# Local attention of two layers: quarter-array scores, sums out of the exponential, division before turning, four unrolled batches

**Profiler page.** How to read it: one execution, slowest core, us unless ns; L and a number is a source line. 1 busy time by engine, 2 the same in 40 slices (tenths; PEclk the granted TensorE clock), 3 DMA queues, 4 the chain that set the end, 5 groups by cost and what they waited for, 6 DMA issues and landing times. The chain is left out here.

```text
span 2711.9 us, 44296 instructions
## 1 busy us (share of the span) xinstructions
PE 2234.9 (82%) x12012; PEld 1421.4 (52%) x12012; DVE 2003.6 (74%) x5078; ACT 1294.4 (48%) x2291; POOL 952.1 (35%) x744
## 2 busy tenths in 40 slices
PE   7968787769999975999985877887876888888877
PEld 3322232247777733777743646564632556565633
DVE  4558888658888855888848878777735878787844
ACT  4234553436666631444444554545453635454544
POOL 0059999520000033444424352525200515252400
PEclk9879999969999986999997999899997989898999
DMA  1022222221211035222010000000000000000000
GB/s 57 2 94 93 93 93 94 93 65 32 63 32 63 1 110 180 48 49 54 23 59 9 1 0 0 0 0 0 0 24 8 1 1 0 0 0 0 0 0 31
DMA packets 40583, 100.21 MB, mean 37 GB/s; under 512 B 4072, under 2 KB 13056, under 8 KB 39488
## 3 DMA queue, kind: packets, MB, share of 16 engines
q1 hardware_dynamic: 40416, 98.28, 11.4%
HBM read 82.67 MB, written 16.12 MB: 36 GB/s over the span
## 5 line engine op out<-in xcount | busy, mean ns | idle before, releaser
L572 DVE TENSOR_TENSOR_SCAN ms_st<-ms_ring,ms_inp 128x1024 f32<-128x1024 f32 x128 | 289.4, 2283 | 49.0 <-POOL ms_inp L539 34.7
L607 PE MATMUL ms_p_y<-ms_st,k_consts 128*128 128x512 f32 x512 | 260.0, 636 | 76.7 <-DVE ms_st L572 76.5
L539 POOL TENSOR_TENSOR ms_inp<-ms_w,ms_Bb 128x1024 f32<-128x1024 f32 x128 | 296.3, 2367 | 8.6 <-DVE ms_st L572 8.6
L1856 POOL TENSOR_TENSOR at_oT<-at_oT 128x512 f32<-128x512 f32 x128 | 164.7, 1287 | 337.3 <-DVE at_oT L1726 337.2
L1680 ACT ACTIVATE at_ss<-at_ms,at_nmx 128x128 f32<-128x128 f32 x512 | 169.1, 391 | 226.0 <-DVE at_nmx L1788 225.9
L835 ACT ACTIVATE mo_hid<-mo_p_up,b_gw 128x512 f32<-128x512 f32 x256 | 169.3, 692 | 133.5 <-PE mo_p_up L82 132.8
L1842 POOL TENSOR_TENSOR at_lns<-at_q,d_dc 128x512 f32<-128x512 f32 x128 | 136.5, 1069 | 261.4 <-PE at_bank L1571 258.6
L82 PE MATMUL at_bank<-at_sh_hi,d_qk_w_hi 128*128 128x512 f32 x256 | 142.8, 558 | 94.6 <-DVE at_sh_lo L75 84.0
L607 PEld LDWEIGHTS ms_p_y<-ms_st,k_consts 128*128 128x128 f32 x512 | 92.0, 196 | 244.0 <-DVE ms_st L572 169.2
L506 ACT ACTIVATE ms_ring<-a_delta 128x1024 f32<-128x1024 f32 x128 | 131.5, 1028 | 184.1 <-DVE ms_st L572 175.0
L1319 ACT ACTIVATE ba_pT<-ba_p_t 128x512 f32<-128x512 f32 x240 | 133.0, 595 | 163.2 <-PE ba_p_t L1203 161.3
(11 more groups left out here) (242 smaller groups left out, 5378.3 us busy)
## 6 DMA issues: line engine op xcount, KB each, us to landing
ms_Bb<-B_scratch SPq DMA_DIRECT2D x16, 2048.0 KB
mo_wb<-w_scratch SPq DMA_DIRECT2D x8, 2048.0 KB
qk_scratch<-rq_hi SPq DMA_DIRECT2D x32, 256.0 KB, 4.4
c_kst<-qk_scratch SPq DMA_DIRECT2D x16, 416.0 KB
c_qx<-qk_scratch SPq DMA_DIRECT2D x64, 104.0 KB
bw_w_full<-in_W SPq DMA_DIRECT2D x2, 2048.0 KB
qk_scratch<-rq_lo SPq DMA_DIRECT2D x16, 256.0 KB, 4.5
k_x<-in_xT SPq DMA_DIRECT2D x1, 2048.0 KB, 8.7
```

Source lines behind the costliest of these rows:

```text
L539: nc.gpsimd.tensor_tensor(inp[:, at % NI, :], w[:, c, :], Bb[:, q % 2, i, :], ALU.mult).then_inc(inp_done, 1)
L572: nc.vector.tensor_tensor_scan(st[:, at % NT, :], ring[place(b, k) % ND][:, :], inp[:, at % NI, :], 0.0, ALU.mult, ALU.add).then_inc(st_do ...
L607: last = nc.tensor.matmul(p_y[:, c, a, :], ident, st[:, at % NT, a * TILE:(a + 1) * TILE], start=False, stop=n == NS - 1)
L1856: nc.gpsimd.tensor_tensor(tsum[:, n % 4, :], turned[:, n % 2, 0, :], turned[:, n % 2, 1, :], ALU.add).then_inc(sum_done, 1)
```

**Timings so far.**

| | us |
|---|---|
| median of the runs | 2709.51 |
| the profiled execution, its own time | 2713.57 |
| its span | 2711.9 |
| busy in the span: PE, DVE, ACT, POOL | 2234.9, 2003.6, 1294.4, 952.1 |
| mean granted clock of PE | 0.921 |
| first layer's attention: first and last batch begin to end | 1449.2 to 1968.0 |
| second layer's attention | 2096 to 2610 |
| first batch, from its first instruction on DVE to that of the second batch | 129.1 |

**Computes.**

```python
def _layer(x, wqkv, qs, ksc, wo, ...):
    h = shift_token(x)
    q, k, v = jnp.split(h @ wqkv, 3, axis=-1)          # to heads
    q = l2norm(q) * qs
    k = l2norm(k) * ksc                                # t / clip(norm(t), 1e-12)
    q, k = rotary_xpos(q, k)                           # t*cos*scale + rotate_half(t)*sin*scale
    o = local_attention(q, k, v)
    x = x + o @ wo
    ...
def local_attention(q, k, v):
    bq = q.reshape(b, h, w, WINDOW, d) * QK_SCALE
    ...
    bk, bv = (look_around(bk), look_around(bv))        # the window before and the own one
    sim = jnp.einsum('bhwid,bhwjd->bhwij', bq, bk)
    mask = (i < j) | (i > j + WINDOW) | (j == -1)
    attn = jax.nn.softmax(jnp.where(mask, -max, sim), axis=-1)
    return jnp.einsum('bhwij,bhwjd->bhwid', attn, bv).reshape(b, h, n, d)
```

**Modification.** The rotation stage: queries are no longer normalised. Their squares are summed per head by four matmuls of 32 columns for each half of the tokens, the inverse norm is turned to lie along the queries' partitions, and it enters as the scale of the exponential (and times the negated maximum as its bias). Keys are normalised as before, without the bound by DVE (a constant is added ahead of the logarithm); DVE scales all keys, POOL only adds. Units alternate between q and k. The attention stage: one matmul of 64 rows by 64 columns of the array for each head and window of queries, four such to a 128-row tile of two heads; the exponential's accumulator gives the sum; POOL divides the probabilities ahead of turning; they are turned by plain matmuls against the identity, 64 columns each; values are the stationary operand of 64 columns, so the output needs no turning. The shifted copy of v is made by DMA. The loops over batches and tiles are unrolled, and the next batch's v is projected, and its inputs split, during the end of a batch's attention.

```diff
-                nc.vector.memset(v[:, :, :], 1.0).then_inc(init, 1)
-                nc.vector.memset(v_mid[:, :, :], 1.0).then_inc(init, 1)
+                nc.vector.memset(v_mid[0:WIN, 0, :], 1.0).then_inc(init, 1)
...
-                    nc.vector.tensor_scalar(ss[:, n % 2, :], bank[4 + n % 2][:, :], TINY, None, ALU.max).then_inc(ss_done, 1)
...
-                        nc.vector.tensor_copy(v_mid[WIN:P, t, :], v[0:WIN, t, :]).then_inc(mid_done, 1)
...
+                        sp.dma_start(v_mid[WIN:P, t0:t0 + 4, :], v[0:WIN, t0:t0 + 4, :]).then_inc(mid_in[j], 16)
+                        sp.dma_start(v_mid[0:WIN, t0 + 1:t1 + 1, :], v[WIN:P, t0:t1, :]).then_inc(mid_in[j], 16)
...
-                with nc.vector.Fori(0, NB) as b:
...
-VF = HF * (DF + 1)
+VF = HF * DF
...
+                def squares_k(u):
...
+                    nc.tensor.matmul(bank[4 + ku % 2][:, :], blocks, sqk[:, ku % 2, :], start=True, stop=True).then_inc(kss_mm, 1)
+                def squares_q(b, j):
...
                     for r in range(4):
+                        last = nc.tensor.matmul(bank[6][32 * r:32 * r + 32, :], zsel, sqq[:, r, :], start=True, stop=True)
+                    last.then_inc(qn_mm, 1)
+                def turn_norms(b, j):
...
+                    for i in range(4):
+                        last = nc.tensor.matmul(bank[7][:, i * HF:(i + 1) * HF], qn[:, 1, i * QT:(i + 1) * QT], sel8,
+                                                start=True, stop=True)
+                    last.then_inc(qt_mm, 1)
+                def scores(H):
+                    b = H // NH2
+                    i, hf = slot(H)
...
+                    for rr in range(2):
+                        r = 2 * hf + rr
+                        for z in range(2):
+                            rows = slice(z * WIN, (z + 1) * WIN)
+                            for e in range(2):
+                                c0 = i * QT + e * WIN
+                                last = nc.tensor.matmul(bank[2 * hf + z][e * WIN:(e + 1) * WIN, rr * KW:(rr + 1) * KW],
+                                                        q[rows, r, c0:c0 + WIN], k[rows, r, c0:c0 + KW], start=True, stop=True)
+                    last.then_inc(s_done, 1)
+                def turn(H):
+                    b = H // NH2
+                    i, hf = slot(H)
...
+                    for p in range(2):
...
+                        for c in (2 * p, 2 * p + 1):
+                            last = turn_block(bank[4 + hf], c, pr[:, H % RP, c, :])
+                    last.then_inc(t_done, 1)
+                def turn_block(to, c, block):
+                    for cc in range(2):
+                        last = nc.tensor.matmul(to[cc * WIN:(cc + 1) * WIN, c * QT:(c + 1) * QT],
+                                                block[:, cc * WIN:(cc + 1) * WIN], ident, start=True, stop=True)
+                    return last
+                def values(H):
+                    g, b = H // 2, H // NH2
+                    i, hf = slot(H)
...
+                    for rr in range(2):
+                        r = 2 * hf + rr
+                        for e in range(2):
+                            for z in range(2):
+                                hd, c0 = 2 * r + z, (2 * rr + z) * QT + e * WIN
+                                last = nc.tensor.matmul(
+                                    bank[6 + g % 2][z * WIN:(z + 1) * WIN, r * QT + e * WIN:r * QT + (e + 1) * WIN],
+                                    (v if e else v_mid)[:, i, hd * DF:(hd + 1) * DF], prT[:, hf, c0:c0 + WIN],
+                                    start=True, stop=True)
+                    last.then_inc(av_done, 1)
...
+                for b in range(NB):
+                    if b == 0:
+                        for t in range(NI):
+                            value_product(b, t)
+                    project(NU * b)
                     for n in range(NU):
                         if n + 1 < NU:
+                            project(NU * b + n + 1)
+                        if n % 2 == 1:
+                            squares_k(NU * b + n)
+                        if n == 8:
+                            squares_q(b, 0)
+                        if n == 12:
+                            turn_norms(b, 0)
+                    squares_q(b, 1)
+                    h0 = NH2 * b
+                    scores(h0)
+                    scores(h0 + 1)
+                    turn_norms(b, 1)
+                    for H in range(h0, h0 + NH2):
+                        if H + 2 < h0 + NH2:
+                            scores(H + 2)
+                        turn(H)
+                        if H > h0:
+                            values(H - 1)
+                    if b + 1 < NB:
+                        output(b, 0)
+                        value_product(b + 1, 0)
+                        values(h0 + NH2 - 1)
+                        for t in range(1, 6):
+                            value_product(b + 1, t)
+                        output(b, 1)
+                        for t in range(6, NI):
+                            value_product(b + 1, t)
+                    else:
+                        values(h0 + NH2 - 1)
+                        output(b, 0)
+                        output(b, 1)
 
...
+                def exponential(H, c):
+                    i, hf = slot(H)
...
+                    nc.scalar.activation(pr[:, H % RP, c, :], ms[:, H % 2, c, :], ACT.Exp, bias=nb[:, H % 2, c:c + 1],
+                                         scale=rnq[:, i, 4 * hf + c:4 * hf + c + 1], accum_out=den[:, H % 2, c:c + 1]
+                                         ).then_inc(exp_done, 1)
...
+                for b in range(NB):
+                    h0 = NH2 * b
+                    inverse_norm_q(b, 1)
+                    for c in range(4):
+                        exponential(h0, c)
+                    for H in range(h0, h0 + NH2):
+                        for c in range(4):
+                            if H + 1 < h0 + NH2:
+                                exponential(H + 1, c)
+                            if c == 1 and H % 2 == 1 and H - h0 >= 3:
+                                leave_out(H // 2 - 1)
+                        if H % 2 == 0:
+                            evacuate(H)
+                    if b + 1 < NB:
+                        leave_values(b + 1, 0)
+                        leave_out(NI * b + NI - 1)
+                        for t in range(1, NI):
+                            leave_values(b + 1, t)
+                    else:
+                        leave_out(NI * b + NI - 1)
 
...
+                def scale(ku):
+                    b = ku // NK
+                    u = 2 * ku + 1
+                    j, z, r = unit(u)
...
+                    nc.vector.scalar_tensor_tensor(out=k[:, r, WIN + j * TILE:WIN + (j + 1) * TILE], in0=rn[:, ku % 2, :],
+                                                   scalar=NORM_CAP, in1=tsum[:, ku % 4, :], op0=ALU.min, op1=ALU.mult
+                                                   ).then_inc(k_done, 1)
+                def maximum(H, c):
+                    i, hf = slot(H)
...
+                    z, rr = c % 2, c // 2
+                    nc.vector.tensor_tensor_reduce(ms[:, H % 2, c, :], bank[2 * hf + z][:, rr * KW:(rr + 1) * KW],
+                                                   masks[:, 0 if i == 0 else 1, :], 1.0, -3e38, ALU.add, ALU.max,
+                                                   mx[:, H % 2, c:c + 1]).then_inc(max_done, 1)
+                def bias(H):
+                    i, hf = slot(H)
...
+                    nc.vector.scalar_tensor_tensor(out=nb[:, H % 2, :], in0=mx[:, H % 2, :], scalar=-1.0,
+                                                   in1=rnq[:, i, 4 * hf:4 * hf + 4], op0=ALU.mult, op1=ALU.mult
+                                                   ).then_inc(bias_done, 1)
+                def inverse_sum(H, p):
...
+                    nc.vector.reciprocal(rs[:, H % 2, 2 * p:2 * p + 2], den[:, H % 2, 2 * p:2 * p + 2]).then_inc(rs_done, 1)
...
+                for b in range(NB):
+                    u0, h0 = NU * b, NH2 * b
+                    rotate(u0)
                     for n in range(NU):
                         if n + 1 < NU:
+                            rotate(u0 + n + 1)
+                        if n == 13:
+                            leave_norms(b, 0)
+                        if n % 2 == 1 and n > 1:
+                            scale((u0 + n) // 2 - 1)
+                    scale((u0 + NU) // 2 - 1)
+                    for H in (h0, h0 + 1):
+                        for c in range(4):
+                            maximum(H, c)
+                        bias(H)
+                    leave_norms(b, 1)
+                    inverse_sum(h0, 0)
+                    inverse_sum(h0, 1)
+                    for H in range(h0, h0 + NH2):
+                        if H + 2 < h0 + NH2:
+                            for c in range(4):
+                                maximum(H + 2, c)
```

(161 more changed lines are left out.)

370 lines of the change are left out of this document (161 added, 209 removed).

**Effect.** New time over old: 0.8872, so faster.

The changed kernel takes 2404.18 us (median of 4 runs, 2400.47 to 2406.6) where the kernel before takes 2710.57 us (4 runs): 306 us less, a ratio of 0.8872 with a 95% interval of 0.8841 to 0.8902.

A forecast was written before the change was run, and what follows sets the result against it. DVE was taken to set the pace, PE close behind. Rotation 9, tiles 12 and values, tail and loop turn 8 make 29 us for each of 8 batches, 232 us; 222 us off 2709.5 predicts 2488 us, between 2410 and 2590.

The forecast's parts named there:

- DVE as the limit with PE close behind: Where the change acts: DVE busy 43.2 of 47.5 us in the rotation stage, 51.0 of 59.1 us in the tile stage.
- narrow matmuls overlap: PE in the tiles: 48 matmuls instead of 28, but four of 128x32 started every 0.22 us, four full ones took 1.15 us.
- The warning that they run one after another: Quarters and halves each near 0.25 us: PE over 10 us a tile, about 2765 us in all; slower given 0.04.
- the tile's landing point: Tile stage: from 7.4 us a tile, DVE and ACT both land near 5.7 us, giving 12 us a batch.
- the gaps between stages: Values (11.7 us), tail and loop turn (10.8 us) of a batch are partly filled with each other, giving 8 us.
- The rotation: Rotation stage: DVE loses the bound, 10.8 us a batch; PE loses half its square sums, about level with DVE; 9 us taken.
- The allowance: Whole kernel: 222 us taken off instead of 232; shorter fills and lost memsets set against pipeline starts that could not be priced.

**Why the prediction fell short of the gain.**

**The main cause of the 306 us** is the work taken off DVE. In the kernel before, DVE was the pace in the tile stage, busy 50.5 of 58.1 us in a batch, at 7.02 us a tile in the first layer and 6.76 us in the second. The division of the outputs took 4.1 us of a tile in 16 instructions on 64 partitions (8 reciprocals, 8 products). Taking only the 8 reciprocals away made the tile 5.57 us and the whole kernel 80 us shorter, so that stream did set the pace. The change divides the probabilities in 4 instructions of 128x256 on another engine and adds only small ones to DVE; the pitch fell to 4.77 us, where ACT is the pace, 37.0 of 37.5 us busy. Without the reciprocals DVE already waited 0.58 us a tile for PE, so the last part of the way, from 5.57 to 4.77 us, needed the shorter work of PE or the loops written out as well; no run parts these.

Of the 38.4 us won in a batch the tiles gave 18.0 us. The way from the last key scaling to the first exponential gave 10.0 us: there DVE had copied v for 9.1 us, and the first scores waited 4.28 us for these copies, which the DMA makes now. The rotation gave 7.9 us, with 16 bounds of 0.676 us gone from DVE, and the tail 2.5 us. The second cause is the loops: written out alone, in the kernel before, they gave 57 to 64 us. This and the 80 us overlap, as both make DVE's stream in the tiles shorter by the same gaps.

**The direction and the engine were right.** The prediction named DVE as the limit with PE close behind, and the forecast that narrow matmuls overlap held: 8 quarters of scores are issued in 0.42 us against 0.97 us for the 4 full ones. The warning that they run one after another did not come true.

**The step that failed: the tile's landing point.** The prediction put DVE and ACT "near 5.7 us" a tile and took 12 us a batch; it is 4.77 us and 18.0 us. It had counted the products of the division (2.3 us) but named the reciprocals only as "more", where the whole division held DVE for 4.1 us, and it did not sum the streams that are left: ACT's is 8 x 0.48 + 2 x 0.48 = 4.8 us, and DVE's busy time is 26.1 / 37.5 x 4.77 = 3.3 us. Its start was off too: it divided the 59.1 us of the tile stage by 8 and got 7.4 us, which counts the waits at both ends of the stage, while one tile followed the other after 7.02 us. And its own two numbers, 7.4 and 5.7, give 13.6 us a batch and not 12. With ACT's accumulators it was right to add something, but they cost 0.09 us each: without them the exponentials came every 0.385 us instead of 0.48, and the kernel took 2385.34 us against 2404.18. Eight batches at 6 us make 48 of the 84 us that were missed. That sum takes the first layer's batch for all; in the second layer the tiles gave about 2 us less and the other stages more.

**The second term too small: the gaps between stages.** The prediction took 8 us for the values, the tail and the loop's turn; 10.0 + 2.5 = 12.5 us were won, another 36 us in all. Part of this is the loop itself: with the loops of the kernel before written out and nothing else changed, the kernel took 2647.59 us, a ratio of 0.9788, or 57 to 64 us less. That has two shares in a batch of the first layer: 5.0 us in the tail with the turn of the batch loop, and 4.4 us in the tile stage, where the maxima of one half followed each other every 0.30 us instead of 0.21. The second share had no term in the prediction, although the maxima's pitch stood in its trace. The rest is the projection of v and its shifted copies. The wait for the copies is gone, and the projection stands in the tail, where PE is busy 17.4 of 17.6 us now and was busy 9.45 of 15.0 us; how the gain divides between these two is not shown by a run.

**The rotation** was forecast at 9 us, with PE level with DVE behind it, and gave 7.9 us, 9 us too much in all; PE is the fuller one now, busy 33.0 us up to the first exponential against DVE's 28.9. **The allowance** of 10 us for pipeline starts was not needed. Together 48 + 36 - 9 + 10 = 85 us, the difference between 2488 and 2404.

**Moving work off an engine is worth only its excess.** With the division put back on DVE the changed kernel took 2414.43 us, 10 us more, though DVE got 1.7 us more work a tile. In the tiles where DVE had room beside ACT's 4.8 us next to nothing was lost (4.8 to 4.9 us a tile). In those where it also splits the next batch's inputs its stream passed ACT's, and they took 5.0 to 5.8 us.

**Open.** What each of the changes on PE's side (quarters, values as the stationary operand, no turning of the output) would give alone was not run. Without the accumulator ACT waits for PE's turning, 0.16 us in tiles of 4.32 us and 0.5 to 0.8 us in those with splits, where PE in turn waits for POOL and POOL for DVE's reciprocals; so the chain is near. Turning by plain matmuls of 64 columns, 0.85 us for half a tile against 0.42 to 0.47 us by transposes, is the part of it that grew.

**To carry to other kernels.**

Sum the new stream of every engine per tile, from the pitch between like instructions and not from their durations, and let the longest sum be the forecast; "somewhere near" costs more than the arithmetic. Count small instructions by number: 16 on 64 partitions held DVE for 4.1 us of a 7.0 us tile. Read the pitch of every tile before you average: with the division on DVE the mean of 5.1 us hid tiles of 4.8 us and tiles of 5.6 us with different limits. And look for a pitch that differs between like instructions of one stream (0.30 against 0.21 us here): it went when the loop was written out, and it also went, with the loop kept, when 8 short instructions a tile were left out, so ask what else fills the stream before you put it down to the loop.

**What the runs showed of the hardware.**

- Written out, the loops over the same work gave 6.37 us a tile, where the looped tiles took 7.02 us in the first layer and 6.76 us in the second. With the loops kept and the reciprocals left out the slow maxima (0.30 us) were gone as well. What slows them is open.
- An exponential with an accumulator and a scale by rows has a pitch of 0.48 us for 128x128, with the scale alone 0.385 us, with neither 0.30 us. The 0.20 us record of reading the accumulator overlaps the next exponential by half, and its net price is 0.09 us.
- DVE's scaling by the inverse norms, two SBUF operands of 128x512, took 1.39 us as a tensor_tensor before (0.82 us for the last one of each batch), and 0.68 us as a scalar_tensor_tensor after (1.28 us for one in each batch). The form did not decide this. Every one over 0.7 us, in both kernels, began while POOL ran an instruction and ended 0.54 to 0.56 us after it: one began at 1605.73, POOL's addition ran from 1605.29 to 1606.58, and DVE ended at 1607.13. Where POOL's addition began behind DVE's scaling in the changed kernel, DVE took 0.68 us and the addition 1.68 us instead of 1.28. Whichever began second waited.
